# Moving the first feed-forward row turns and the split of u1 into the last cross-attention group of a decoder block

## The edit

The loads of the first z rows move from pairs 3 to 6 of the last cross-attention group to pairs 0 to 3, their norms from pairs 4 to 7 to pairs 1 to 4. The eight turns and splits of these rows become side steps at units 10 to 24, and so do the loads of u1 (units 5 and 15), its rounding on GpSimd (11 and 21) and, in a step of its own four units later, its difference on VectorE (15 and 25). For this, u2_all and zT are placed first in the feed-forward memory, so that the turned rows (hT3) and u1 lie over tiles that the last group no longer reads; two waits (rows_low) guard that. The down products come ahead of most of what follows the barrier, and b1's transposes come after them.

```diff
@@ -233,6 +233,10 @@
     return order
 
 
+def z_turn(g, i):
+    return [("turn", "z", g, i // 2, i % 2), ("split", "z", g, i // 2, i % 2)]
+
+
 def cross_order():
     tile = lambda g, t: ("y", g, t) if t < TILES else ("c", g, t - TILES)
     load = lambda g, t: ("load", *tile(g, t))
@@ -278,32 +282,28 @@
                 side[(5 + j) * XUH + 3].append([load(g + 2, j)])
         if g + 1 == NG:
             for j in range(TILES):
-                side.setdefault((3 + j) * XUH, []).append([("load", "z", 0, j)])
+                side.setdefault(j * XUH, []).append([("load", "z", 0, j)])
             for j in range(TILES):
-                side.setdefault((4 + j) * XUH, []).append([("norm", "z", 0, j)])
+                side.setdefault((1 + j) * XUH, []).append([("norm", "z", 0, j)])
+            for i in range(2 * TILES):
+                side.setdefault(10 + 2 * i, []).append(z_turn(0, i))
+            for i, at in enumerate((5, 15)):
+                side.setdefault(at, []).append([("u1_load", i)])
+                side.setdefault(at + 6, []).append([("u1_split", i)])
+                side.setdefault(at + 10, []).append([("u1_rest", i)])
         body, late = attention_order(g * XPAIRS * XUH, XPAIRS * XUH, side, lead)
         order += body
     return order + late
 
 
 def ffn_order():
-    turn = lambda g, i: [("turn", "z", g, i // 2, i % 2), ("split", "z", g, i // 2, i % 2)]
-    order = [("u1_load", 0), ("u2_zero",)]
-    for i in range(2 * TILES):
-        order += turn(0, i)
-        if i == 1:
-            order += [("u1_load", 1), ("iw_load", 0)]
-        if i == 2:
-            order.append(("b1_load",))
-        if i == 3:
-            order.append(("iw_load", 1))
-        if i in (1, 3):
-            order.append(("u1_split", (i - 1) // 2))
-    order += [("b1",), ("b1_out",)]
+    order = [("u2_zero",), ("iw_load", 0), ("b1_load",), ("iw_load", 1)]
     down = lambda g, i: [("down", g, i // 2, i % 2)] + ([("down_out", g, i // 2)] if i % 2 else [])
     for i in range(2 * RB):
         order += down(0, i)
-    order += [("b2_load",), ("iw", 0, 0), ("iw", 0, 1)]
+        if i == 1:
+            order += [("b2_load",), ("iw", 0, 0)]
+    order += [("iw", 0, 1), ("b1",), ("b1_out",)]
     for g in range(NG):
         plan = {f: [] for f in range(FB)}
         if g:
@@ -316,7 +316,7 @@
                 plan[f].append([("load", "z", g + 1, i)])
                 plan[f + 1].append([("norm", "z", g + 1, i)])
             for i in range(2 * TILES):
-                plan[i + 9].append(turn(g + 1, i))
+                plan[i + 9].append(z_turn(g + 1, i))
             for i in range(2 * RB):
                 plan[i + 17].append(down(g + 1, i))
         if g == 0:
@@ -511,17 +511,17 @@
     raw_kvd = xg[:, 1, 0:KB * XD].rearrange("p (k n) -> p k n", k=KB)
 
     mem = ExitStack()
+    u2_all = sb("u2_all", [P, FB, RANK], F32, mem)
+    zT = [sb(f"zT_{n}", [P, RB, GT], F32R, mem) for n in ("hi", "lo")]
     hT3 = [sb(f"hT3_{n}", [P, KB, GT], F32R, mem) for n in ("hi", "lo")]
     u1s = [sb(f"u1_{n}", [P, KB, RANK], F32R, mem) for n in ("hi", "lo")]
     v2s = [sb(f"v2_{n}", [P, RB, D], F32R, mem) for n in ("hi", "lo")]
     v1_all = sb("v1_all", [P, RB, 2, INTER], F32, mem)
-    u2_all = sb("u2_all", [P, FB, RANK], F32, mem)
     v1s = [[sb(f"v1_{n}{i}", [P, 2, RB, P], F32R, mem) for n in ("hi", "lo")] for i in range(3)]
     u2s = [[sb(f"u2_{n}{i}", [P, RB, P], F32R, mem) for n in ("hi", "lo")] for i in range(3)]
     pT = [[sb(f"pT{i}_{n}", [P, RB, GT], F32R, mem) for n in ("hi", "lo")] for i in range(2)]
     inner = [sb(f"inner{i}", [P, GT], F32, mem) for i in range(2)]
     inner_hl = [sb(f"inner_hl{i}", [P, 2, GT], F32R, mem) for i in range(2)]
-    zT = [sb(f"zT_{n}", [P, RB, GT], F32R, mem) for n in ("hi", "lo")]
     b1c = sb("b1_cols", [P, 2 * FB], F32, mem)
     b2_all = sb("b2_all", [P, D], F32, mem)
     mem.close()
@@ -628,8 +628,16 @@
     def group_turned(e, ph, g):
         e.wait_ge(sem["split_lo"], max(SPLIT["split", ph, g, m, 1] for m in range(TILES)) + 1)
 
+    def rows_low(e):
+
+        for kind in ("lowq_out", "lowkv_out"):
+            _, full, use = bank_of(kind, NG - 1)
+            e.wait_ge(full, use + 1)
+
     def turned_free(e, ph, g):
 
+        if ph == "z" and g == 0:
+            rows_low(e)
         if g:
             last_use = {"x": ("q_out", g - 1, KV_HEADS - 1), "y": ("lowq_out", g - 1), "c": ("lowkv_out", g - 1),
                         "z": ("down_out", g - 1, RB - 1)}[ph]
@@ -1384,7 +1392,7 @@
                     xr[U % 2][:, :, :].rearrange("p a (r o) -> p a r o", o=1).to_broadcast([P, TILES, 2, XD]),
                     ALU.mult)
                 t.then_inc(sem["xnormed"], 1)
-            elif kind == "u1_split":
+            elif kind == "u1_rest":
                 i = at[0]
                 buf, land, count = row_of("u1_load", i)
                 e.wait_ge(sem["u1_hi"], i + 1)
```

## What the kernel has to compute

```python
x = x + self_attention(layernorm(x))
x = x + cross_attention(layernorm(x), ctx)
z = layernorm(x)
P = z @ U1                       # 1024 -> 256
H = P @ V1 + b1                  # 256 -> 2 * 2752
act = silu(H[..., :2752]) * H[..., 2752:]
x = x + (act @ U2) @ V2 + b2     # 2752 -> 256 -> 1024
```

## The kernel as it stood

| | us |
|---|---|
| median of three runs | 1537.75 (1535.91 to 1538.12) |
| the profiled execution | 1539.78 |
| its span in the profile | 1538.0 |
| TensorE matmul busy | 1393.0 (91%) |
| VectorE busy | 908.7 (59%) |
| ScalarE busy | 704.8 (46%) |
| GpSimd busy | 523.7 (34%) |

### Profiler output for the unedited kernel

One profiled execution on the slowest core, in us unless ns is written; L12 is line 12 of the kernel. 1 busy time (PEld: TensorE's weight loads), 2 busy tenths in 40 slices (PEclk: granted clock), 3 DMA queues, 4 the chain that ended last, 5 costly groups with the idle time before them and its releaser, 6 DMA issues.

```text
span 1538.0 us, 22614 instructions
## 1 busy us (share of the span) xinstructions
PE 1393.0 (91%) x8423; PEld 981.8 (64%) x8423; DVE 908.7 (59%) x1611; ACT 704.8 (46%) x1584; POOL 523.7 (34%) x466
## 2 busy tenths in 40 slices
PE   5888899999999996868989899896999999999998
PEld 3555455555555553447667677675788888887886
DVE  5468555836774563547658486473563663673645
ACT  5165503541452254026747476472553354454452
POOL 2047503851674168112112121031442342342320
PEclk9999899999999998979999999997999999999999
DMA  5776634574537351455536445257210310310111
GB/s 192 104 141 129 118 69 125 92 115 106 108 60 118 105 82 44 147 152 141 164 96 166 137 111 137 70 151 259 76 57 0 110 56 1 110 55 1 69 69 55
DMA packets 94881, 157.55 MB, mean 102 GB/s; under 512 B 9910, under 2 KB 49076, under 8 KB 94772
## 3 DMA queue, kind: packets, MB, share of 16 engines
q1 hardware_dynamic: 94772, 156.11, 41.0%
HBM read 82.15 MB, written 25.17 MB: 70 GB/s over the span
## 4 chain that ended last, share of the span: by engine, by line
PE 66%; DMA 10%; DVE 9%; ACT 5%; issue 4%; SPq 3%; POOL 3%; DVEq 0%; POOLq 0%; ACTq 0%
PE bank L937 15%; PE bank L949 7%; PE bank L863 7%; DMA q_stack<-hi_lo 6%; PE bank L744 5%; PE bank L922 3%; PE bank L698 3%; PE bank L877 3%; PE bank L778 3%; PE bank L758 3%; PE bank L791 2%; PE bank L821 2%; PE bank L848 2%; PE bank L962 2%; DMA xq_stack<-xhi_lo 2%
## 5 line engine op out<-in xcount | busy, mean ns | idle before, releaser
L1465 POOL TENSOR_TENSOR fold<-wide 128x512 f32<-128x512 f32 x128 | 163.2, 1286 | 238.7 <-ACT wide L1017 222.1
L1017 ACT ACTIVATE wide<-bank 128x512 f32<-128x512 f32 x256 | 150.0, 596 | 144.0 <-PE bank L778 141.4
L1270 DVE TENSOR_REDUCE neg_top<-bank 128x2 f32<-128x512 f32 x256 | 170.6, 680 | 61.2 <-PE bank L758 59.7
L1541 POOL TENSOR_TENSOR v_lo<-v_all,v_hi 128x512 fp32r<-128x512 f32 x88 | 122.7, 1396 | 246.5 <-ACT v_hi L1102 246.5
L778 PE MATMUL bank<-q_stack,k_stack 98*128 98x512 f32 x256 | 138.7, 545 | 4.0 <-ACT wide L1017 3.7
L937 PE MATMUL bank<-pT_hi,v_hi 128*128 128x512 f32 x352 | 137.3, 390 | 2.6 <-POOL v_lo L1541 2.6
L937 PE MATMUL bank<-pT_hi,v_lo 128*128 128x512 f32 x352 | 137.2, 390 | 0.0
L937 PE MATMUL bank<-pT_lo,v_hi 128*128 128x512 f32 x352 | 136.9, 389 | 0.0
L1422 DVE SCALAR_TENSOR_TENSOR inner<-bank,b_cols,inner 128x512 f32<-128x512 f32 x88 | 65.9, 749 | 112.6 <-PE bank L937 109.3
L758 PE MATMUL bank<-k_stack,q_stack 96*128 96x256 f32 x512 | 111.6, 305 | 16.1 <-DMA q_stack<-hi_lo 13.9
L1034 ACT ACTIVATE wide<-bank,neg_max 128x256 f32<-128x256 f32 x256 | 120.2, 489 | 10.0 <-DVE neg_max L1298 10.0
(11 more groups left out here) (176 smaller groups left out, 3136.5 us busy)
## 6 DMA issues: line engine op xcount, KB each, us to landing
q_stack<-hi_lo SPq DMA_DIRECT2D x96, 256.0 KB, 5.7
xin<-x_scratch SPq DMA_DIRECT2D x33, 512.0 KB, 4.7
xq_stack<-xhi_lo SPq DMA_DIRECT2D x128, 128.0 KB, 2.4
x_res<-in_x SPq DMA_DIRECT2D x22, 512.0 KB, 4.7
x_scratch<-x_res SPq DMA_DIRECT2D x16, 512.0 KB, 2.8
xin<-in_ctx SPq DMA_DIRECT2D x16, 512.0 KB, 4.6
x_group<-x_scratch SPq DMA_DIRECT2D x32, 256.0 KB, 3.3
x_scratch<-x_group SPq DMA_DIRECT2D x32, 256.0 KB, 2.6
```

Of the source, the lines that this page charges most:

```text
L1017: act.activation(PT[m % PT_RING][:, :], tiles[m % 2][:, :], ACT.Exp).then_inc(sem["tile_exped"], 1)
L1270: dve.tensor_reduce(neg_top[U % 2][:, r, b, :], tops[n % 2][:, :].rearrange("p (a b) -> p a b", a=QT), AX.X, ALU.max, negate=True).then_in ...
L1465: pool.tensor_tensor(fold[f % FOLD_RING][:, :], PT[2 * f % PT_RING][:, :], PT[(2 * f + 1) % PT_RING][:, :], ALU.add).then_inc(sem["folded" ...
L1541: pool.tensor_tensor(lo[:, :, :, 0:n], inner_gu(f, n), hi[:, :, :, 0:n].bitcast(F32), ALU.subtract).then_inc(sem["iw_lo"], 1)
```

## Timing with the edit

New time over old: 0.9959, so close to no change.

The changed kernel took 1530.43 us (median of 20 runs, 1526.62 to 1537.27) against 1537.76 us (20 runs) before. The ratio is 0.9959 with a 95% interval of 0.9949 to 0.9969: by the ratio 6.3 us faster (the two medians differ by 7.3), where 15 were forecast. The profiled execution took 1537.27 us, the longest of its 20 runs, with a span of 1535.5 us, only 2.5 less than the span before.

The account below looks back on a forecast made before the run. The prediction took the kernel to be bound at the seam by a chain, not an engine's throughput. About 19 us gained there less 4 added in the last group gave 15 us gained: 1522.7 us, between 1518 and 1528.

Parts of the forecast that it names:

- the seam: From the last x_group addition to gate and up: turns, splits and u1 leave the chain, gate and up start about 19 us earlier.
- the loop: Last cross-attention group: eight added turns cost 2.6 us, u1 differences and loads another 1.4, so 4 us lost.
- The 48 down matmuls: At the seam: start near 1047, take about 11.5 us instead of 12.80, end near 1058.5.
- the weights' way: At the seam: 1.5 MB load 4 us, some 2 to start and 2 to split, ready at 1059, about equally long.
- What lies behind the seam: From gate and up on: TensorE busy 40.94 of 41.13 us, so any earlier start should reach the end.
- The price of the turns: Last group: a pair with turns takes 8.65 us against 8.01, 0.65 us for each of four pairs, 2.6 in all.
- u1's differences and the loads: Last group: u1 differences on VectorE and loads in front of the stack copies add 1.4 us together.
- The loads in front of the stack copies: Last group: loads ahead of the stack copies, counted with u1's differences in one term of 1.4 us.
- The named risk: Last group: each turn waits 2.5 us for one of two shared banks, 20 for eight, about 1539 us; slower 0.03.
- Range and chances: Whole kernel: between 1518 and 1528 us; faster 0.95, same 0.02, slower 0.03.

## Afterwards

### Why the prediction was half right: the seam gave what was forecast, the loop took three times as much

**Main cause.** The change gained 6.3 us instead of 15 because the eight turns, put at every second unit, came too close to the other users of two PSUM banks. These users are the turns, the queries of the next pair and xfin, the step that turns a pair's output back. TensorE waited for a bank 4.9 us in front of xfin (four waits) and 3.6 us in front of turns (three waits), and the last group's eight output additions took 62.4 us from first to last instead of 50.05. With the same eight turns placed at the first and fourth of a pair's four units, as the earlier groups have them, the additions took 53.6 us and the kernel 1524.5 us, 0.9912 of the time before. Of the 8.8 us between 62.4 and 53.6, 1.35 are a fall of the clock that only the profile of the changed kernel had.

**The seam: right.** The prediction said that turns, splits and u1 leave the chain behind the barrier, that the down products start at once behind the last output's turn-back, and that gate and up come about 19 us earlier. From the last addition to gate and up it took 12.5 us instead of 31.8, 19.3 less. The 48 down matmuls took 11.2 us, where 11.5 was said, and gate and up then waited last for the weights' way (load to 1071.4, then rounding and difference of 2 us), which was forecast as about equally long.

**What lies behind the seam: right but for the clock.** The prediction had any earlier start of gate and up reach the end and put nothing against it. TensorE is busy 41.82 of 42.00 us there, so the head start is not given back by waits. But the first 24 gate-and-up matmuls took 7.16 us instead of 5.73, at a granted clock of 0.79 instead of 1.00; before, the lower clock fell on the down products (12.80 us at 0.89). With 0.89 in the last 22 us, 2.9 us were lost behind the start of gate and up in this execution. In the five experiments it was 1.5 to 1.7 us three times and nothing twice. What decides it stays open.

**The price of the turns: the step that failed.** The prediction took 0.65 us a pair, read from an earlier group in which pairs with two turns came every 8.65 us; with 1.4 us for u1's differences and the loads its sum had 4 us for the loop, and 13.4 were measured (about 2.4 of them at a lower clock). The 0.65 was right for turns spaced as they are there: with spaced turns and u1's differences moved to the end of the loop the pairs came every 8.65 to 8.81 us, the loop took only 2.9 us more than before the change, and the kernel took 1522.8 us, the forecast time. But the diff spaces them otherwise, and there the pairs took 9.2 to 12.3 us. The row gave the price of the work, not of the place. The order of the banks' users, which the code shows, is what should have been checked: in the earlier groups turn, queries, xfin and turn each have a unit of their own; in the changed loop a turn and xfin follow each other at one unit, one unit behind the queries, so that both need banks whose readers have not run yet. Two edits showed the two waits apart. With xfin alone moved one unit later its wait for the queries went, and the turns waited on (4.6 us); the kernel took 1527.4 us. With all turns one unit later the turns' waits went and xfin's stayed (5.2 us); it took 1527.2 us.

**Why the readers are late.** The order puts the rounding and the difference of a turn one unit behind the turn itself. In one pair the turn's matmuls ended at 1010.41, and ScalarE began to round it at 1013.06, behind its steps of the next unit. The bank's last reader is the difference on VectorE, in line behind that engine's other steps: the rounding was done by 1013.65, but the difference ran at 1014.36, behind the statistics of a layer norm and a reduction. So 2.65 us of the delay lie ahead of the rounding and 0.71 ahead of the difference. The Trainium skill, page "TensorE: Matmul & The Clock Gate", section "Architectural detail: the array is 16× 32×32, not 1× 128×128", says that ScalarE's and VectorE's queues are strictly first in, first out; the trace agrees: the steps of either engine run in the order of the list. VectorE's line is also what u1's differences lengthened:

```profile
1021.49 1.22 DVE L1399 TENSOR_TENSOR u_lo<-x_res,u_hi 128x1024 fp32r<-128x1024 f32 x1
...
1023.82 1.27 DVE L1197 BATCH_NORM_STATS2 bn<-x_res 128x6 f32<-128x512 f32 x2
...
1026.17 0.68 DVE L1209 TENSOR_TENSOR hT_lo<-bank,hT_hi 128x512 fp32r<-128x512 f32 x1
...
1027.00 0.63 PE L706 MATMUL bank<-ident,xin 128*128 128x128 f32 x4 [2.20 <-DVE hT_lo L1209]
...
1028.79 1.09 PE L914 MATMUL bank<-ident,xattnT 128*128 128x128 f32 x4 [1.16 <-DVE xhi_lo L1365]
```

In this timeline of the changed kernel a difference of u1 and the norm's statistics stand ahead of the difference of a turn, and the next turn waits 2.20 us; this is the pair of 12.3 us. The prediction put u1's differences and the loads at 1.4 us together. Moved to the end of the loop with the crowded turns, the differences alone gave 2.9 us between the additions, and the kernel took 1527.7 us. The turns' waits fell from 3.6 to 2.5 us, and the clock's fall behind the wait of 2.20 us (1.35 us) did not come. With spaced turns moving them gave 0.7 us. That they cost mainly by way of the waits for a bank and what followed fits these numbers; it is not shown apart from the clock. How much of the 0.7 is noise stays open.

**The loads in front of the stack copies** (the DMA copies of the queries) were feared and cost nothing that shows: TensorE's waits for the stack copies in the last group fell from 4.4 to 1.7 us, and with the turns spaced and the same loads in the same places, the group's first addition came 30.2 us after the last one of the group before, as before the change (30.1). In the changed kernel it was 31.2, with the clock at 0.79 from 977 to 985 us.

**The named risk was the right one.** The prediction's strongest way to a slower kernel had each turn wait for one of two shared banks by 2.5 us. The waits that were measured came to 8.5 us in seven, not 20 in eight, which took more than half of the gain that was forecast and not all of it. Range and chances gave them too little: a time between 1518 and 1528 left no room for a loop 9 us dearer than in the sum.

### What to carry to other kernels

When work is moved into a loop, its price read from another loop holds only for the same places in the order. List who uses each shared buffer in turn, and see that between the step that takes one and the last reader of the one before there is a whole step of the loop: here moving the same work in cost 13.4 us with one spacing of the turns (about 2.4 of them at a lower clock) and 3.6 with another. A wait whose releaser the waiting step does not read points to a buffer. Here another order of the same work cured most of it, and taking work out of the reader's line gave a little more; a third bank was not tried.

### What was not expected of the hardware

TensorE's clock fell in the middle of the loop. Behind the two bank waits of 2.20 and 1.16 us above, the busy time by stretch of the changed kernel shows:

```profile
1026.00:1029.00 3.00, 0.84 (x5) 0.66 (x6) 2.64 (x5) 1.23 (x5) 1.41 (x2) 0.95 0.38 87
...
1028.76:1031.70 2.94, 2.91 (x12) 1.49 (x12) 0.69 (x1) 0.00 (x0) 1.01 (x1) 0.50 0.39 89
```

The engine was busy 0.84 of 3.00 us, and for the next 2.9 us the granted clock was 0.50, the 1.2 GHz level: xfin's four matmuls took 1.09 us there and 0.63 in the pair before. From xfin to the next score matmul it took 1031.71 - 1028.79 = 2.92 us, in the pair before 1018.55 - 1016.98 = 1.57: after the waits another 1.35 us went. That the waits brought the fall about is not shown: with all turns one unit later TensorE waited up to 2.0 us for a bank, and in all five experiments the granted clock was 1.00 from 984 to 1048 us. The Trainium skill, page "TensorE: Matmul & The Clock Gate", section "What's actually happening", says that the clock has two levels and is at the lower one when the engine was idle. The 0.50 of this row is that level, but TensorE had not been idle throughout: it was busy 0.84 of the 3.00 us before.

The clock fell elsewhere too. From 977 to 985 us, ahead of the first turn, it was 0.79, and the first of the eight additions came 31.2 us after the last of the group before, where 30.1 to 30.2 were measured in the kernel before and in four of the experiments (in the other, xfin's own move added a unit). The first 24 gate-and-up matmuls ran at 0.77 to 0.79 in four of the six profiled executions with early turns, 7.2 to 7.4 us, and took 5.7 in the other two. In the page of the kernel before, four slices of forty, not two, stand below 9 tenths; one of them, at 7 tenths, is the seam. A fall cost about 1 to 1.5 us in these traces, and one execution has it where another has none.
